# Turning the layer-0 result by 32 x 32 blocks on VectorE and transfers through device memory, with one projection tile later in TensorE's order

### What is the reference?

```python
def L0(X, A, Wv, bv, aw, ab, Wk, bk):          # layer 0
    Xw = X @ Wv + bv
    sj = Xw @ aw[:d, 0]; si = Xw @ aw[d:, 0]
    e = leaky_relu(sj[:, None, :] + si[:, :, None] + ab[0], negative_slope=0.2)
    alpha = A * exp(e)
    transition = alpha / (sum(alpha, axis=-1, keepdims=True) + 1e-12)
    H = 0; Xk = X
    for k in range(3):
        H = H + Xk @ Wk[k] + bk[k]
        Xk = einsum('bij,bjd->bid', transition, Xk)
    return relu(H)

def L1(x, adj, ...):                           # layer 1
    query, keyt, value = x @ Wq.T + bq, x @ Wk.T + bk, x @ Wv.T + bv
    weight = adj * exp(einsum('bqd,bkd->bqk', query, keyt))
    weight = weight / sum(weight, axis=2, keepdims=True)
    return einsum('bqk,bkd->bqd', weight, value)

x1  = layernorm(x + L0(x, adj, ...))
out = layernorm(x1 + L1(x1, adj, ...))
```

### What was edited?

For graphs 1 to 14 the eight TensorE transposes go. VectorE instead transposes each x1 tile in 32 x 32 blocks into `x1_blocks`, which lies where the buffers `y1` and `h` lie. SyncE then stores the blocks in four transfers (one for each 32 partitions) to an array in device memory, waits for all four, and loads the array back with the partition blocks in the other order, into the space of `r`. ScalarE and VectorE make `x1t_hi` and `x1t_lo` from this SBUF copy. ScalarE's leaky and exp passes stand ahead of `x1t_hi`, and VectorE's `x1t_lo` later in the step. Graphs 0 and 15 go as before. In the middle steps projection tile 2 moves from before ty1 to behind it, beside tile 3.

```diff
-        y1 = sb("y1", [P, 2, D])
+        y1_h = sb("y1_h", [P, 2, 2, D])
+        y1, h = y1_h[:, 0, :, :], y1_h[:, 1, :, :]
-        h = sb("h", [P, 2, D])
+        x1_blocks = y1_h[:, :, :, :].rearrange("p k t d -> p (k t d)").rearrange("p (q c t r) -> p q c t r", q=4, c=C, t=T)
+        x1t_raw = shared[:, 0:1024].rearrange("p (b c t r) -> p b c t r", b=4, c=C, t=T)
+        x1_dram = nc.dram_tensor("x1_blocks_moved", (4, 32, 4, T * D // 4), f32, kind="Internal").ap()
...
+            def x1_by_dma(self, k):
+                return 1 <= self.it + k < B - 1
+
+            def x1_moves(self, k):
+
+                return self.it + k
...
+        def in_blocks(part, c):
+            return part[:, c, :].rearrange("p (t b r) -> p t b r", t=T, b=4)
...
                     wait(sp, r_ready, at.tile(0, T - 1))
                     load_x(at.slot(2), at.graph(2))
+                if at.x1_by_dma(0):
+                    n = at.x1_moves(0)
+                    wait(sp, x1_blocks_ready, T * n)
+                    wait(sp, x1t_loaded, 16 * (n - 1))
+                    for b in range(4):
+                        sp.dma_start(x1_dram[:, :, b, :].rearrange("q j f -> j q f"),
+                                     x1_blocks[32 * b:32 * b + 32, :, :, :, :].rearrange("j q c t r -> j q (c t r)")
+                                     ).then_inc(x1_stored, 16)
+                    sp.wait_ge(x1_stored, 64 * n)
+                    sp.dma_start(x1t_raw.rearrange("p b c t r -> p (b c t r)"),
+                                 x1_dram.rearrange("q j b f -> (q j) (b f)")).then_inc(x1t_loaded, 16)
...
             def x1_transposes(at):
+                if at.x1_by_dma(1):
+                    return
...
-                xw(at, (0, 1, 2))
+                xw(at, (0, 1))
                 for t in range(T):
                     ty1(at, t)
-                xw(at, (3,))
+                xw(at, (2, 3))
                 pv(at, 0)
...
+                if at.x1_by_dma(1):
+                    leaky(2)
+                    exp_alpha(1)
+                    leaky(3)
+                    exp_alpha(2)
+                    exp_alpha(3)
                 if at.live(1):
                     for c in range(C):
-                        wait(act, x1t_done, at.chunk(1, c))
                         if c == 0:
                             wait(act, scores_done, at.done(0))
-                        act.activation(x1t_hi[:, c, :], X1T[c][:, :], ACT.Copy).then_inc(x1t_hi_ready, T // C)
+                        if at.x1_by_dma(1):
+                            wait(act, x1t_loaded, 16 * at.x1_moves(1))
+                            act.activation(in_blocks(x1t_hi, c), x1t_raw[:, :, c, :, :].rearrange("p b t r -> p t b r"),
+                                           ACT.Copy).then_inc(x1t_hi_ready, T // C)
+                        else:
+                            wait(act, x1t_done, at.pe_chunk(1, c))
+                            act.activation(x1t_hi[:, c, :], X1T[c][:, :], ACT.Copy).then_inc(x1t_hi_ready, T // C)
...
                 def y1_full(t):
                     wait(dve, inv0_ready, at.tile(1, t))
                     wait(dve, xw1_ready, at.tile(1, t))
+                    if t == 0 and at.x1_by_dma(0):
+                        wait(dve, x1_stored, 64 * at.x1_moves(0))
...
-                    xw_steps(at, (0, 1) if at.is_step(-1) else (0, 1, 2))
+                    xw_steps(at, (0, 1))
...
+                def block_transpose(t):
+
+                    if at.live(1) and at.x1_by_dma(1):
+                        wait(dve, x1_ready, at.tile(1, t))
+                        dve.transpose(x1_blocks[:, :, :, t, :].rearrange("p q c r -> p c q r"),
+                                      x1[:, t, :].rearrange("p (c q r) -> p c q r", c=C, q=4)).then_inc(x1_blocks_ready, 1)
...
                     norm0(0)
                     mean_var0(3)
                     norm0(1)
+                    block_transpose(0)
+                    block_transpose(1)
+                    if at.live(0) and at.live(2):
+                        xw_steps(at, (2,))
+                    norm0(2)
+                    norm0(3)
+                    block_transpose(2)
+                    block_transpose(3)
                     if at.live(0) and at.live(2):
                         xw_steps(at, (3,))
-                    norm0(2)
-                    norm0(3)
...
                 residual1(3)
                 mean_var1(2)
                 stat1(3)
+                if at.x1_by_dma(1):
+                    x1t_lows()
```

More of the change, by code:

```diff
@@ L148, in gnn_two_layer_kernel @@
         out_stored = sem("out_stored")
+        x1_stored, x1t_loaded = sem("x1_stored"), sem("x1t_loaded")
+        x1_blocks_ready = sem("x1_blocks_ready")
         consts_made = sem("consts_made")
@@ L206, in done, with pe_chunk @@
                 return self.tile(k, T - 1)
+            def pe_chunk(self, k, c):
+                if self.it + k < 0:
+                    return 0
+                return (T if self.it + k else 0) + (c + 1) * (T // 2)
             def loads(self, k):
                 return 16 * ((self.it + k) // 2 + 1)
+            def x1_by_dma(self, k):
+                return 1 <= self.it + k < B - 1
+            def x1_moves(self, k):
+                return self.it + k
             def stores(self, k):
@@ L600, in step @@
                     xw_tile(1)
-                    if not at.is_step(-2):
+                    if at.is_step(-1):
                         xw_tile(2)
-                    if at.is_step(-1):
                         xw_tile(3)
@@ L615, in step @@
                 if at.live(0) and at.live(2):
+                    xw_tile(2)
                     xw_tile(3)
@@ L656, in step @@
                     xw_tile(3)
[L657 to L660, removed]
+                if not at.x1_by_dma(1):
+                    leaky(2)
+                    exp_alpha(1)
+                    leaky(3)
+                    exp_alpha(2)
                 if at.live(1):
                     g_tiles()
-                exp_alpha(3)
+                if not at.x1_by_dma(1):
+                    exp_alpha(3)
                 if at.is_step(-2):
@@ L845, in norm0 @@
                             wait(dve, x1_bv_ready, at.done(0))
-                            wait(dve, x1t_done, at.done(0))
+                            if not at.x1_by_dma(0):
+                                wait(dve, x1t_done, at.pe_chunk(0, C - 1))
                         if t % 2 == 0:
@@ L913, in step, with x1t_lows @@
                 mean_var1(0)
-                if at.live(1):
+                def x1t_lows():
                     for c in range(C):
                         wait(dve, x1t_hi_ready, at.chunk(1, c))
-                        split_lo(x1t_lo[:, c, :], X1T[c][:, :], x1t_hi[:, c, :]).then_inc(x1t_lo_ready, T // C)
+                        if at.x1_by_dma(1):
+                            split_lo(in_blocks(x1t_lo, c), x1t_raw[:, :, c, :, :].rearrange("p b t r -> p t b r"),
+                                     in_blocks(x1t_hi, c)).then_inc(x1t_lo_ready, T // C)
+                        else:
+                            split_lo(x1t_lo[:, c, :], X1T[c][:, :], x1t_hi[:, c, :]).then_inc(x1t_lo_ready, T // C)
+                if at.live(1) and not at.x1_by_dma(1):
+                    x1t_lows()
                 inverse1(2)
```

### Where does the old version spend its time?

The page is one execution under the profiler, slowest core; times in us unless marked ns, Lnnn a source line. Parts: engine busy times, 40 slices in busy tenths (PEclk is TensorE's granted clock), DMA queues, the critical chain, the costliest instruction groups (busy, mean ns, idle before and its releaser), DMA issues.

```text
span 636.0 us, 12162 instructions
## 1 busy us (share of the span) xinstructions
PE 615.5 (97%) x4240; PEld 571.7 (90%) x4240; DVE 535.5 (84%) x1376; ACT 310.5 (49%) x643; POOL 362.5 (57%) x455
## 2 busy tenths in 40 slices
PE   4899999999999999999999999999999999999995
PEld 3798899999999999999999999999999999999984
DVE  5688898887888979898897888978788897978886
ACT  1436255453645545365454635455365454635534
POOL 1639176482846828376482746738375582834742
PEclk9999999999999999999999999999999999999998
DMA  8510210404003040210404013040310404010001
GB/s 278 210 33 2 100 35 1 166 1 165 2 31 137 1 166 2 105 63 1 166 2 166 1 43 125 1 167 0 125 42 2 166 2 166 1 64 38 35 2 66
DMA packets 12350, 45.74 MB, mean 72 GB/s; under 512 B 1536, under 2 KB 3584, under 8 KB 10240
## 3 DMA queue, kind: packets, MB, share of 16 engines
q1 hardware_dynamic: 12288, 44.97, 19.5%
HBM read 36.57 MB, written 8.39 MB: 71 GB/s over the span
## 4 chain that ended last, share of the span: by engine, by line
PE 87%; DVE 7%; ACT 2%; issue 1%; DMA 1%; POOL 1%; SPq 1%; POOLq 0%; DVEq 0%; ACTq 0%
PE bank L338 40%; PE bank L384 12%; PE bank L306 7%; PE bank L386 6%; PE bank L327 4%; PE bank L323 4%; PE bank L322 4%; PE bank L456 2%; PE bank L457 2%; PE bank L460 2%; PE bank L444 2%; DVE p_lo L687 1%; DVE shared L744 1%; DMA x_bv<-in_bk_dram 1%; PE bank L397 1%
## 5 line engine op out<-in xcount | busy, mean ns | idle before, releaser
L338 PE MATMUL bank<-y_hi,alpha_hi 128*128 128x256 f32 (+1 forms) x512 | 144.9, 283 | 2.7 <-POOL alpha_lo L1044 2.2
L338 PE MATMUL bank<-y_hi,alpha_lo 128*128 128x256 f32 (+1 forms) x512 | 144.6, 282 | 0.0
L338 PE MATMUL bank<-y_lo,alpha_hi 128*128 128x256 f32 x512 | 144.2, 282 | 0.0
L988 POOL TENSOR_SCALAR var<-mv 128x2 f32<-128x2 f32 x64 | 18.7, 292 | 175.0 <-DVE mv L840 158.8
L338 PEld LDWEIGHTS bank<-y_hi,alpha_hi 128*128 128x128 f32 x512 | 97.4, 190 | 4.8 <-POOL alpha_lo L1044 2.6
L1044 POOL TENSOR_TENSOR alpha_lo<-alpha,alpha_hi 128x512 fp32r<-128x512 f32 x63 | 97.6, 1549 | 5.3
L338 PEld LDWEIGHTS bank<-y_hi,alpha_lo 128*128 128x128 f32 x512 | 97.2, 190 | 0.6
L338 PEld LDWEIGHTS bank<-y_lo,alpha_hi 128*128 128x128 f32 x512 | 97.4, 190 | 0.0
L595 ACT ACTIVATE xw<-bank 128x256 f32<-128x256 f32 x64 | 24.4, 381 | 122.0 <-PE bank L384 118.7
L338 PE MATMUL bank<-v_hi,p_hi 128*128 128x258 f32 x256 | 74.9, 292 | 0.2 <-DVE p_lo L687 0.2
L338 PE MATMUL bank<-v_hi,p_lo 128*128 128x258 f32 x256 | 72.4, 283 | 0.0
(11 more groups left out here) (118 smaller groups left out, 1785.9 us busy)
## 6 DMA issues: line engine op xcount, KB each, us to landing
adj_sb<-in_adj_t_dram SPq DMA_DIRECT2D x16, 1024.0 KB, 6.1
xt<-in_x_t_dram SPq DMA_DIRECT2D x16, 512.0 KB, 6.9
x_sb<-in_x_dram SPq DMA_DIRECT2D x16, 512.0 KB, 4.9
out_dram<-shared SPq DMA_DIRECT2D x15, 512.0 KB, 3.0
shared<-in_w_all_dram SPq DMA_DIRECT2D x3, 256.0 KB, 4.7
out_dram<-shared SPq DMA_DIRECT2D x2, 256.0 KB, 2.0
x_bv<-in_bk_dram SPq DMA_DIRECT2D x1, 384.0 KB, 7.2
shared<-in_wq_bq_dram SPq DMA_DIRECT2D x1, 257.0 KB, 7.0
```

The costliest lines, as they stand in the source:

```text
L338: last = pe.matmul(dst[:, 0:y.shape[-1]], a[:, j, nodes(t)], y[:, j, :], start=(j == 0 and n == 0), stop=(j == T - 1 and n == 2))
```

### What were the times without the change?

| | |
|---|---|
| time, median of 3 | 638.19 us (637.99 to 638.94) |
| profiled execution | 637.75 us, its span 636.0 us |
| PE busy | 615.5 us, 97% |
| DVE (VectorE) busy | 535.5 us, 84% |
| ACT (ScalarE) busy | 310.5 us, 49% |
| POOL (GpSimd) busy | 362.5 us, 57% |
| granted TensorE clock | 0.997 |
| chain that ended last | PE 87%, DVE 7%, ACT 2%, DMA 1% |
| transfers | 45.74 MB, mean 72 GB/s |

### What did the forecast say?

TensorE was taken as the bound; per step a 3.2 us wait plus a 0.3 us hold less 0.87 us of transposes gave +2.6 us, times 14 = +37 us: 675 us, range 652 to 700.

### Did it help?

New time over old: 1.1185, so slower.

The changed kernel takes 714.89 us (median of 4; 713.0 to 715.65) against 638.57 us before in the same comparison (637.99 to 639.57): +76.3 us, a ratio of 1.1185 (95% interval 1.116 to 1.121). It became slower, as forecast; the time lies above the forecast range of 652 to 700 us.

The account below looks back on a forecast made before the run.

Parts of the forecast that it names:

- TensorE bounds the stage: Where the change acts, aggregation, eight transposes and g follow without a gap; removing the transposes saves 0.87 us in 14 graphs.
- The last block is ready 5.1 us before TensorE wants to begin g: VectorE's last block transpose is ready near 309.3 in the step's time; TensorE wants to begin g at 314.4.
- The trip through device memory: Stores, load and half of x1t_hi end at 317.6, covered by three aggregation tiles of 1.44 us; TensorE waits some 3.2 us.
- The stores may queue behind the x load issued shortly before: On the transfers ahead of g: a way the result may be worse than +37 us, with no size given.
- A hold of 0.3 us ahead of the transposes of u: VectorE makes u of the fourth tile after the last block, which may hold the transposes of u up by 0.3 us.
- The clock: TensorE's idle time ahead of g may cost granted clock; named only as a possible worsening, with no size given.
- The later tile was taken as free: Third projection tile later: layer 0's last tile about 2.1 us earlier, VectorE passes of 0.85 us against it; no separate cost.

Follow-up runs that it names:

- the kernel with one transfer on the way: Changed kernel, but the load g waits for reads 512 KB from input x_t without waiting for the four stores, which still run: 682.55 us, ratio 1.0673.

### Why was the prediction right in direction and too small in size?

The main cause of the measured +76.3 us: g, which TensorE began right behind the attention tiles before, now waits 3.8 us in each of 14 steps for x1 to come back from device memory (52.7 us in all), and in that wait, or soon behind it, TensorE's granted clock falls to 0.50, so that g's matmuls stand 0.43 and not 0.23 us apart (29.4 us, 28.8 of them by the half rate). The saved transposes give back only 12.2 us, and moving the projection tile costs about 6 us by itself.

- **TensorE bounds the stage, and the transposes are worth 0.87 us x 14 = 12 us.** Right. With nothing waiting for the transfers and the passes in their old order, the kernel took 636.24 us where the later tile alone took 645.83: 9.6 us, and 3.4 us more of waits for `y_lo` stand against it.

- **The last block is ready 5.1 us before TensorE wants to begin g.** Right in size (347.05 us against 352.28 us in the step shown, 5.2 us), but not by the working. Its terms, 309.96 less 2.1 for the later tile, plus four transposes of 0.4 and 0.85 for the moved tile's passes, give 310.3 us and not 309.3, which would have made the wait 4.2 us and the forecast 689 us. In the trace the last x1 tile came 1.8 us earlier in relation to g's turn than before, and only the last two transposes, 0.7 us, stood behind it: all the other added passes took 0.3 us of the 2.1 us. That the forecast place was met is in part luck.

- **The trip through device memory is serial and longer than the three attention tiles that cover it.** Right, and nearly in size. The prediction took 4.5 us from the first store's issue to the load's issue and 3.2 us for the load; measured in one step: 5.1 us and 3.2 us. It expected a wait of 3.2 us a step, and 3.8 us came. With half of the bytes in the same transfers the kernel still took 709.97 us, so the two landings, one behind the other, set it, and hardly the volume.

- **The stores may queue behind the x load issued shortly before.** Not seen. In the step shown the x load landed at 348.12 us, 1.05 us behind the first store's issue, and still the first store landed 2.0 us behind its issue; over all 14 steps that was 2.0 to 2.3 us. The one that came late was in most steps the fourth store, 3.8 us in the step shown.

- **A hold of 0.3 us ahead of the transposes of u.** Did not come in the middle steps: in the step shown, u of the fourth tile was made from 346.97 to 347.36 us, and TensorE reached those transposes at 347.54 us.

- **The clock was left out of the sum.** This is the step that failed. The prediction put the cost of granted clock behind the idle time at nothing, named it only as a way in which it could get worse, and its range ended at 700 us; the slow g alone is 29.4 of the 39.9 us between forecast and measurement. In the changed kernel the granted clock is 1.00 up to 354 us in a step, TensorE idles from 352.3 to 356.2 us, and the clock is 0.50 from 356 to 359 us. With 28 matmuls of no use in each wait, the clock stayed at 1.00, g to v took 42.5 and not 68.0 us in all, and the kernel took 685.78 us, 29.1 us less. That also shows that contended operands or banks do not make g slow. The Trainium skill, page "TensorE: Matmul & The Clock Gate", section "What's actually happening", says that a gate sets TensorE's rate by how busy it has been of late; the trace agrees (0.50 behind the idle time, 1.00 with the idle time filled).

- **The later tile was taken as free.** Missed. Alone it made the kernel 0.85% slower (645.83 us against 639.54): steps of 38.19 and not 37.99 us, and one wait of 2 us in the first full step, because two tiles and not three hide the making of `y1_lo`.

- **A second limit stands right behind the transfers, and the prediction did not look at it.** The change puts x1t_hi behind all of ScalarE's leaky and exp passes and x1t_lo behind VectorE's last statistics. With the transfers off g's way but these orders kept, the kernel still took 682.2 us: two waits of 0.8 and 1.2 us in each step, and the clock fell in most. With the passes back in their old places it took 636.24 us. In the changed kernel the transfers hide most of it: the load lands later (355.4 us) than ScalarE's last exp ends (352.7 us), and the waits for `x1t_lo` are 0.6 us in all. So the causes overlap and do not add: taking the transfers off g's way gives back 33 us, and putting the passes back as well another 46 us. What the old orders would give with the transfers still on the way, no run here tells.

The books: predicted +37 us; the slow g +29.4; a longer gap 52.7 - 14 x 3.2 = +7.9; later tile +6.3; the hold that did not come -4.2: +76.4, against +76.3 measured.

What stays open: part of the profile's early time. g's first matmul comes at 49.9 us in the changed kernel and in that with the later tile alone, at 47.1 us before and at 47.3 us in the kernel with one transfer on the way, with the same orders up to there. Here too the clock differs: from 14 to 18 us and from 31 to 35 us the granted clock is 0.57 in the first two and 1.00 in the other two. Why it fell there in some executions and not in others, no run here tells.

### What carries over to other kernels?

A transfer that leaves the core and comes back costs two landings and the issues, one behind the other: here 8.3 us for 512 KB, and 7.9 us for half of it. Before trading TensorE work for it, count what TensorE has to do between the last input and the first use: here 5.2 us of cover stood against 9.2 us from the last block to g, for 0.87 us saved. Price every gap on a saturated TensorE twice, once as time and once as the slow stretch behind it (here 3.8 us and 2.1 us a step). When a wait is taken away, look at what the passes on the other engines, put in order around that wait, now hold up.

### What did the runs show of the hardware that was not expected?

**Short waits already cost the clock.** With nothing on g's way waiting for a transfer, but ScalarE's and VectorE's passes in the order of the change, TensorE waited 0.81 us, ran four matmuls of g and waited 1.18 us, and then the granted clock was 0.50 (340 to 342 us). The same pair of waits did it in 11 of 14 steps and not in the other three. In the kernel with one transfer on the way, waits of 1.7 to 2.2 us did it in 11 steps, while a wait of 2.0 us in another step, and pairs of 1.6 and 0.5 us and of 1.3 and 0.7 us, did not. So the length of the wait alone does not decide it. Halving the wait (52.7 to 28.0 us in all) took 10.2 us off the 28.8 us that the half rate costs while g runs.

**A data transfer's end came late where an instruction load fell into it.** The time from the first store's issue to the load's issue was 4.2 to 5.3 us in all 14 steps of the changed kernel, and 3.6 us in nine of the 14 steps with the wait filled. The 40 slices between these two issues show the busy tenths of the DMA engines and their rate, and below them one queue's packets, MB and share; first a step of the changed kernel (347.07 to 352.2 us), then one of the filled kernel (375.04 to 378.7 us):

```profile
DMA  3120002989778888999668671000100000000000
GB/s 128 64 96 32 32 0 72 232 192 240 176 200 216 192 192 176 264 351 455 208 192 240 192 200 40 8 8 8 16 8 16 24 24 24 24 24 8 0 0 0
...
q8 instruction: 1, 0.02, 1.1%
```

```profile
DMA  1201000005889977889989899995668764200000
...
q1 hardware_dynamic: 583, 0.54, 53.7%
```

In the first, most of the transfer is over by two thirds of the stretch, and then 8 to 24 GB/s trickle on; the filled kernel's step, with no instruction packet, has no such tail. In each of the changed kernel's 14 steps an instruction packet of 0.9 to 1.6 us began 0.2 to 2.8 us behind the first store's issue. In the filled kernel four of the five slow steps (5.0 to 5.3 us) had one that began 2.0 to 2.7 us behind it, the fifth (4.6 us) one at 0.5 us, and in the nine quick ones none of more than 0.3 us began between the issue and 3.3 us behind it. It is seen together and was not isolated by a run.
